# Whole 32-bit products in the first gated layer, its weight tests moved to layer h2, and the loads in another order

## The chip, the cores and the metric

The kernel runs on the 8 cores of one Trainium2 chip, one sequence of 512 rows of 128 numbers on each core. The cores share nothing in the computation; all get the same weights. The metric is the device time of the slowest core in microseconds; the median of several runs counts. TensorE (PE) multiplies, VectorE (DVE), ScalarE (ACT) and GpSimd (POOL) do the work between the products, and SyncE (SP) and ScalarE issue the loads. Each has its own queue of instructions, in order; semaphores tie them together.

## The reference

A feed-forward block (half weight), an attention block with a gated inner block, and the same feed-forward block again, each behind a layernorm:

```python
def _L0_ffn_ref(x, w1_w, w1_s, w2_w, w2_s, h1_w, h1_s, h2_w, h2_s, w3_w, w3_s):
    def _tlin(x, w, s):
        return jnp.einsum('bsi,oi->bso', x, w) * s
    h = jax.nn.silu(_tlin(x, w1_w, w1_s)) * _tlin(x, w2_w, w2_s)
    h = jax.nn.gelu(_tlin(h, h1_w, h1_s), approximate=False)
    h = jax.nn.gelu(_tlin(h, h2_w, h2_s), approximate=False)
    return _tlin(h, w3_w, w3_s)
x = x + 0.5 * _L0_ffn_ref(_layernorm(x, axis=-1), ...)   # f1 in the kernel
x = x + _L0_attn_ref(_layernorm(x, axis=-1), ...)
x = x + 0.5 * _L0_ffn_ref(_layernorm(x, axis=-1), ...)   # f2, same weights
```

w1 and w2 are 512 x 128, h1 and h2 512 x 512, w3 128 x 512, x is (8, 512, 128), all in 32-bit floats. The values of the five weights are -1, 0 and 1, but the kernel may not take that for granted.

## The kernel before

Everything stays in SBUF: each core loads x and the weights once and writes x once. The 512 rows of the sequence are two halves (j = 0, 1) of 256, the 512 hidden channels four chunks (c = 0 to 3) of 128. A product is 128 x 128 weights by 256 columns of data. The whole order is written by hand, engine by engine; `Ring` hands out PSUM banks in the order of a list of uses, and a product waits until the reader of the bank's last use is done. In the first block, f1, the products of the gated layer and of h1 and h2 go round five banks.

A product of full precision is made of cheap ones (type F32R, of reduced precision): the data is split in a high part (rounded to F32R) and a low part (what is left), and each is multiplied with the weights. That is exact only if the weights fit F32R. So for each pair of weights VectorE or ScalarE tests whether any low 16 bits are set (`dve_low_halves`, `act_low_halves`), TensorE adds up the result over the partitions (`pe_flag`), VectorE writes a flag (`dve_flag`), TensorE reads it into a register (`pe_flag_value`), and each chunk of products branches on the register (`pe_gated_by_flag`, `pe_hidden`) between the F32R copies of the weights and raw 32-bit products. h1 and h2 are loaded and tested in two pieces each (h1a, h1b, h2a, h2b). `w1`, `w2`, `h1`, `h2` are the F32R copies, `raw_...` what was loaded; `dve_weights`, `act_weights` and `weights_hi` make the copies.

The steps of f1, with their names in the profile: moments and normalisation (L150 to L187), transpose of the normalised x (`pe_xT`, L245), its high part on ScalarE (L252) and low part on VectorE (L259), gated products (L288, L289), silu on ScalarE (L296), the gate on VectorE (`dve_gated`, L318), the result's high part on ScalarE (L302) and low part on POOL, or for c = 3 on VectorE (L341), the products of h1 and h2 (`pe_hidden`, L374), their gelus (L383, L385, L398), and the output (`pe_out`, L408, of 32-bit operands w3s and hy). Then comes the attention part, whose first step on TensorE is the transpose hT (L718). `pe_keep_clock` (L688) issues products of zeros that only keep TensorE busy.

SP's queue sets the order of the loads. x and w2 are issued at once, w1 at the same time from ScalarE's queue. Each of the four pieces of h1 and h2 waits for an earlier load to land (w1, w2, h1a, h1b); from w3 on nothing waits:

```python
sp.dma_start(x[:, :, :].rearrange("p i d -> p (i d)"), x_in).then_inc(loaded["x"], 16)
sp.dma_start(raw["w2"], ffn_w12[1]).then_inc(loaded["w2"], 16)
for (name, (t, k)), landed in zip(pieces.items(), ("w1", "w2", "h1a", "h1b")):
    sp.wait_ge(loaded[landed], 16)
```

## Time and profile before

| | |
|---|---|
| runs | 153.94, 154.04, 155.38 us; median 154.04 |
| the profiled execution | 153.35 us; span of its slowest core, 6: 151.7 us |
| spans of cores 0 to 7 | 150.7, 149.8, 151.1, 151.6, 149.8, 148.2, 151.7, 147.9 us |
| busy share of the span on core 6 | PE 86%, ACT 60%, DVE 54%, POOL 23% |
| bytes read | 4.30 MB on each core, nearly all in the first 26 us |
| dearest group | L374, the products of h1 and h2 in f1 and f2: 256 rows, 34.0 us |

The profile is of one execution, on the slowest core unless another is named. Times count in us from the start of that core's span. In a row of a timeline, the number in brackets is the idle time of the engine ahead of the row, with what ended it; "issue" stands for a wait for nothing that the profile shows. A number behind x is how many instructions were merged into the row.

### The profile page before, as it was taken

What the parts mean: (1) busy time and instruction counts of PE and PEld (TensorE: products, weight loads), DVE (VectorE), ACT (ScalarE), POOL (GpSimd) and SP (SyncE); (2) the same over time, 40 slices, a digit from 0 to 9 for tenths busy, and PEclk for the clock granted to TensorE, in tenths of its full rate; (3) what the DMA queues carried; (4) which work ended last, traced back from release to release, by engine and by line L of the source; (5) the groups of instructions that cost most, each with busy time, mean ns of one, the idle gap of its engine ahead of it and who ended that gap; (6) DMA issues with size and microseconds to landing.
All of it is one profiled execution on the core that took longest, in us unless ns stands there. A gap on an engine that the chain in (4) does not pass through costs nothing.

```text
span 151.7 us, 3269 instructions; the slowest of 8 cores (147.9 to 151.7 us)
## 1 busy us (share of the span) xinstructions
PE 131.0 (86%) x923; PEld 98.9 (65%) x926; DVE 81.6 (54%) x206; ACT 91.4 (60%) x199; POOL 35.3 (23%) x65
## 2 busy tenths in 40 slices
PE   4966786999986889999999999976699967899993
PEld 1235676999963546566647655543399755899992
DVE  1489547550366949989966941014464758463011
ACT  3327795574256579849756849684352238997420
POOL 5124550000146570001413214140400113300000
PEclk9999877899999999999999999999999999999999
DMA  2685845000000000000000000000000000000002
GB/s 80 136 217 118 259 156 182 0 4 4 0 4 0 2 0 0 2 4 0 2 0 4 0 0 4 0 0 0 0 6 0 0 4 2 4 4 4 4 0 69
DMA packets 2613, 4.85 MB, mean 32 GB/s; under 512 B 672, under 2 KB 1056, under 8 KB 2592
## 3 DMA queue, kind: packets, MB, share of 16 engines
q1 hardware_dynamic: 2304, 4.30, 10.1%
q8 instruction: 14, 0.23, 0.6%
q10 hardware_dynamic: 288, 0.27, 0.6%
q14 instruction: 7, 0.06, 0.1%
HBM read 4.30 MB, written 0.26 MB: 30 GB/s over the span
## 4 chain that ended last, share of the span: by engine, by line
PE 70%; issue 9%; ACT 8%; DVE 8%; DMA 3%; DVEq 0%; POOL 0%; ACTq 0%; POOLq 0%
PE psum L374 22%; PE psum L846 9%; PE psum L408 7%; PE psum L880 6%; PE psum L806 5%; ACT wide L791 5%; PE psum L271 4%; PE psum L288 4%; DMA x<-in_x 3%; PE psum L289 2%; PE psum L779 2%; PE psum L808 2%; PE psum L729 1%; PE psum L688 1%; PE psum L909 1%
## 5 line engine op out<-in xcount | busy, mean ns | idle before, releaser
L374 PE MATMUL psum<-wide,h 128*128 128x256 f32 x256 | 34.0, 296 | 2.3 <-issue 2.3
L374 PEld LDWEIGHTS psum<-wide,h 128*128 128x128 f32 x256 | 33.1, 204 | 2.7 <-issue 2.7
L815 DVE TENSOR_REDUCE neg_max<-psum 128x1 f32<-128x384 f32 (+3 forms) x44 | 25.7, 637 | 4.4 <-PE psum L808 3.9
L857 ACT ACTIVATE place<-psum 128x512 f32<-128x512 f32 x40 | 22.4, 617 | 9.3 <-PE psum L846 8.8
L806 PE MATMUL psum<-wide,qT 128*128 128x512 f32 (+1 forms) x44 | 18.0, 426 | 0.6 <-ACT qT L785 0.4
L846 PE MATMUL psum<-qT,wide 128*128 128x384 f32 (+2 forms) x64 | 17.9, 356 | 0.3
L868 POOL TENSOR_SCALAR_AFFINE_SELECT place<-place 128x512 f32<-128x512 f32 x16 | 10.0, 635 | 35.2 <-ACT place L857 35.2
L688 PE MATMUL psum<-zero 128*128 128x512 bf16 x47 | 14.7, 443 | 2.0 <-DVE ones L1107 1.9
L178 POOL TENSOR_TENSOR ln_factor<-ln_base,exponent 128x2 f32<-128x2 f32 x8 | 5.6, 703 | 36.0 <-DVE ln_base L158 35.7
L288 PE MATMUL psum<-xT,w 128*128 128x256 f32 x32 | 9.7, 328 | 4.1 <-DVE xT L259 1.9
L398 ACT ACTIVATE hy<-psum,scales 128x256 f32<-128x256 f32 x16 | 7.6, 475 | 8.8 <-PE psum L374 8.6
L846 PEld LDWEIGHTS psum<-qT,wide 128*128 128x128 f32 x64 | 10.3, 192 | 3.1 <-issue 2.8
L416 DVE TENSOR_TENSOR x<-x,psum 128x256 f32<-128x256 f32 x6 | 2.5, 421 | 17.3 <-PE psum L408 17.3
L808 PE MATMUL psum<-mask,ident 128*128 128x128 bf16 (+2 forms) x44 | 11.2, 254 | 0.0
L391 DVE TENSOR_TENSOR wide<-g,wide 128x256 fp32r<-128x256 f32 x16 | 6.8, 424 | 7.1 <-ACT g L385 7.1
L288 PEld LDWEIGHTS psum<-xT,w 128*128 128x128 f32 x32 | 6.5, 202 | 6.3 <-issue 6.1
L688 PEld LDWEIGHTS psum<-zero 128*128 128x128 bf16 x50 | 5.4, 109 | 7.3 <-issue 5.2
L806 PEld LDWEIGHTS psum<-wide,qT 128*128 128x128 f32 x44 | 8.3, 189 | 2.6 <-issue 2.3
L383 ACT ACTIVATE wide<-psum,scales 128x256 fp32r<-128x256 f32 x16 | 7.6, 477 | 3.7 <-PE psum L374 3.1
L341 POOL TENSOR_TENSOR wide<-hf,wide 128x256 fp32r<-128x256 f32 x10 | 7.2, 734 | 10.4 <-ACT wide L302 10.3
L318 DVE SCALAR_TENSOR_TENSOR hf<-psum,scales,g 128x256 f32<-128x256 f32 x16 | 7.5, 481 | 4.0 <-ACT g L296 3.2
L880 PE MATMUL psum<-place,V 128*16 128x256 f32 (+3 forms) x144 | 9.6, 404 | 0.0
(106 smaller groups left out, 210.3 us busy)
## 6 DMA issues: line engine op xcount, KB each, us to landing
raw_h<-in_ffn_h SPq DMA_DIRECT2D x4, 512.0 KB, 6.6
place<-in_attn_w SPq DMA_DIRECT2D x2, 256.0 KB, 8.3
raw_w<-in_ffn_w ACTq DMA_DIRECT2D x1, 256.0 KB, 4.4
x<-in_x SPq DMA_DIRECT2D x1, 256.0 KB, 4.2
raw_w<-in_ffn_w SPq DMA_DIRECT2D x1, 256.0 KB, 5.4
w<-in_ffn_w SPq DMA_DIRECT2D x1, 256.0 KB, 7.6
wa<-in_attn_qkvo SPq DMA_DIRECT2D x1, 256.0 KB, 9.3
iw<-in_attn_w SPq DMA_DIRECT2D x1, 256.0 KB, 8.8
```

Of the source, the lines that this page charges most:

```text
L288: pe.matmul(bank, w[:, cols], self.b.xT[:, j, HI], start=True, stop=False)
L374: last = pe.matmul(bank, w[:, k, cols], self.b.H[:, j, src, k, dp], start=(k == 0 and dp == HI), stop=(k == KC - 1 and dp == LO))
L383: act.activation(self.b.H[:, j, 1, c, HI], bank, ACT.Gelu, scale=scale[:, c:c + 1]).then_inc(self.hi.sem, 1)
L408: last = pe.matmul(bank[:, i * P:(i + 1) * P], self.b.hy[:, j, k, i * P:(i + 1) * P], w[:, k, :], start=(k == 0 and i == 0), stop=(k == KC ...
L688: pe.matmul(psum[:, bank, :], zeros.to_broadcast([P, P]), zeros.to_broadcast([P, S]), start=True, stop=True)
L806: pe.matmul(heads, qT[:, c, i * P:(i + 1) * P], kz[:, HG * c + r0:HG * c + r0 + n, 0:width], start=True, stop=False)
L808: pe.matmul(heads[:, :, i * P:width], ident16[:, :], mask16[:, :].unsqueeze(1).to_broadcast([P, n, P]), start=False, stop=True).then_inc(X ...
L815: v.tensor_reduce(neg_max[:, c % 2, i, r0:r0 + n], seen, AX_X, ALU.max, negate=True).then_inc(X.read["dve"], 1)
L846: last = pe.matmul(bank[:, col:col + S - j * P if j != 3 else S], kz[:, HG * c + r, j * P:(j + 1) * P], qT[:, c, j * P:S], start=True, sto ...
L857: act.activation(PT[:, c % 2, u], psum[:, score_bank(n), :], ACT.Exp, scale=SCALE).then_inc(exps, 1)
L868: g.affine_select(out=view, in_=view, compare_op=ALU.is_ge, fill=0.0, base=0, pattern=[[0, HG], [1, P]], channel_multiplier=-1).then_inc(m ...
L880: last = pe.matmul(psum[SLOT * r:SLOT * r + NV, bank, first:past], V[:, j, HG * c + r, :], PT[:, c % 2, u, at + first:at + past], start=(j ...
```

## The change

The first gated layer (of f1) no longer splits x: one copy of the transposed x in 32 bits (`xTw`, in a part of `place`) is multiplied with the raw w1 and w2 in 32-bit products, one for each chunk and weight, without a branch. ScalarE copies half 0, VectorE half 1, whose transpose moves behind the first chunk's products. The F32R copies and tests of w1 and w2, which f2 still uses, move from the front to the time of layer h2, all on VectorE, and their flag is read in the attention part. ScalarE's copy of h1b goes to POOL. In the test order h1a, h1b and h2a move against the gates and low parts.

SP issues x, then w1, then w2; the pieces of h1 and h2 wait for x, w1, h1a and h1b. The loads from w3 on wait until chunks of layer h1 are filled. The warm-up has 10 products of zeros instead of 12, and those of the flag of w are gone.

The diff without the changes of names, lists and order that only follow from it:

```diff
@@ -262,6 +261,17 @@
         last.then_inc(self.ring.reader(name), 1)
 
 
+    def act_xT_whole(self, act, j):
+        name = ("xT", "a", j)
+        self.ring.wait_filled(act, name)
+        act.activation(self.b.xTw[:, j], self.ring.bank(name, SH), ACT.Copy).then_inc(self.ring.reader(name), 1)
+
+    def dve_xT_whole(self, dve, j):
+        name = ("xT", "a", j)
+        self.ring.wait_filled(dve, name)
+        self.nc.vector.tensor_copy(self.b.xTw[:, j], self.ring.bank(name, SH)).then_inc(self.ring.reader(name), 1)
+
+
     def pe_gated(self, pe, layer, j, weights, parts, chunks=range(KC)):
         self.ring.wait_read(pe, ("xT", layer, j))
         for c in chunks:
@@ -271,6 +281,14 @@
                     last = pe.matmul(bank, w[:, wp, c * P:(c + 1) * P], self.b.xT[:, j, dp],
                                      start=(n == 0), stop=(n == len(parts) - 1))
                 last.then_inc(self.ring.filled, 1)
+
+    def pe_gated_whole(self, pe, j, weights, chunks=range(KC)):
+        self.ring.wait_read(pe, ("xT", "a", j))
+        for c in chunks:
+            for kind, w in zip("au", weights):
+                bank = self.ring.pe_take(pe, ("a", kind, j, c), SH)
+                pe.matmul(bank, w[:, c * P:(c + 1) * P], self.b.xTw[:, j], start=True,
+                          stop=True).then_inc(self.ring.filled, 1)
 
     def pe_gated_by_flag(self, pe, layer, j, weights, raws, inexact, chunks=range(KC)):
         self.ring.wait_read(pe, ("xT", layer, j))
@@ -443,9 +461,8 @@
 def first_uses():
 
     ring = cycle([0, 1, 2, 3, 4])
-    uses = [(("xT", "a", 0), "dve", 5), (("xT", "a", 1), "dve", 6)]
-    for j in range(HALVES):
-        uses += gated_uses("a", j, range(KC), ring)
+    uses = [(("xT", "a", 0), "act_xT", 5)] + gated_uses("a", 0, range(XT_AFTER), ring) + [(("xT", "a", 1), "dve", 6)]
+    uses += gated_uses("a", 0, range(XT_AFTER, KC), ring) + gated_uses("a", 1, range(KC), ring)
     for layer, j in (("h1", 0), ("h1", 1), ("h2", 0)):
         uses += hidden_uses(layer, j, range(KC), ring)
     uses += hidden_uses("h2", 1, range(Y_AFTER), ring) + [(("y", 0), "dve", 5)]
@@ -483,8 +500,9 @@
 UNITS = score_units()
 NU = len(UNITS)
 
-KEEP_CLOCK = {"start": 12, "xT f": 2, "flag w": 4, "hT 0": 2, "qkv 1": 3, "hT 1": 2, "qkv 3": 5, "max": 6,
+KEEP_CLOCK = {"start": 10, "xT f": 2, "hT 0": 2, "qkv 1": 3, "hT 1": 2, "qkv 3": 5, "max": 6,
               "cT 0": 1, "wo 0": 2, "wo": 3, "xT ia": 4, "xT a": 4}
+XT_AFTER = 1
 Y_AFTER = 2
 IY_AFTER = 2
 
@@ -967,22 +980,29 @@
             M.wait_read(dve, ("wo", j))
             v.tensor_tensor(xh[j], xh[j], y2h[j], ALU.add).then_inc(x_done, 1)
 
+        W12 = (raw_w1, raw_w2)
+
         with nc.Block() as block:
             @block.sync
             def _(sp):
                 sp.dma_start(x[:, :, :].rearrange("p i d -> p (i d)"), x_in).then_inc(loaded["x"], 16)
-                sp.dma_start(raw["w2"], ffn_w12[1]).then_inc(loaded["w2"], 16)
-                for (name, (t, k)), landed in zip(pieces.items(), ("w1", "w2", "h1a", "h1b")):
+                sp.dma_start(raw_w1[:, :], ffn_w12[0]).then_inc(loaded["w1"], 16)
+                sp.dma_start(raw_w2[:, :], ffn_w12[1]).then_inc(loaded["w2"], 16)
+                for (name, (t, k)), landed in zip(pieces.items(), ("x", "w1", "h1a", "h1b")):
                     sp.wait_ge(loaded[landed], 16)
                     src = ffn_h[("h1", "h2").index(t)][:, k * HID:(k + 2) * HID]
                     sp.dma_start(raw[name], src).then_inc(loaded[name], 16)
+                A.wait_filled(sp, ("h1", 0, 2))
                 sp.dma_start(w3[:, :, :].rearrange("p k o -> p (k o)"), ffn_w3).then_inc(loaded["w3"], 16)
                 sp.dma_start(s3[:, :], ffn_s3.to_broadcast([P, D])).then_inc(loaded["s3"], 16)
                 sp.dma_start(norms[:, :], attn_norms).then_inc(loaded["norms"], 16)
+                A.wait_filled(sp, ("h1", 1, 0))
                 sp.dma_start(wa[:, :], attn_qkvo).then_inc(loaded["wa"], 16)
                 sp.dma_start(tab[:, :], tables).then_inc(loaded["tables"], 16)
+                A.wait_filled(sp, ("h1", 1, 3))
                 for n in range(2):
                     sp.dma_start(raw[f"iw{n}"], attn_w13[n]).then_inc(loaded["iw"], 16)
+                A.wait_filled(sp, ("y", 0))
                 sp.dma_start(iw2[:, :, :].rearrange("p k o -> p (k o)"), attn_w2).then_inc(loaded["iw2"], 16)
                 for j in range(HALVES):
                     C.wait_read(sp, ("y", j))
@@ -1005,10 +1025,11 @@
                 pool.wait_ge(consts, 1)
                 for j in range(HALVES):
                     ln[0].pool_factor(pool, j)
-                for name in POOL_HI:
-                    weights_hi(pool, name, g.tensor_copy, pool_hi)
-                for j in range(HALVES):
-                    f1.pool_gated(pool, j)
+                weights_hi(pool, "h1a", g.tensor_copy, pool_hi)
+                f1.pool_gated(pool, 0, [0])
+                weights_hi(pool, "h1b", g.tensor_copy, pool_hi)
+                f1.pool_gated(pool, 0, range(1, KC))
+                f1.pool_gated(pool, 1)
                 pool_constants(pool)
                 for j in range(HALVES):
                     ln[1].pool_factor(pool, j)
@@ -1034,16 +1055,12 @@
 
             @block.scalar
             def _(act):
-                act.dma_start(raw["w1"], ffn_w12[0]).then_inc(loaded["w1"], 16)
                 act.dma_start(scales[:, :, :], ffn_scales).then_inc(loaded["scales"], 16)
                 act.wait_ge(dve_consts, 1)
                 act_table(act, ACT.Silu)
-                act_weights(act, "w1")
-                act_weights(act, "w2")
-                f1.act_xT(act, "a", 0, None)
-                f1.act_xT(act, "a", 1, None)
+                f1.act_xT_whole(act, 0)
                 act.wait_ge(loaded["scales"], 16)
-                f1.act_gated(act, 0, scales[:, 0], {2: lambda: act_weights(act, "h1b")})
+                f1.act_gated(act, 0, scales[:, 0])
                 f1.act_gated(act, 1, scales[:, 0], {KC - 1: lambda: act_table(act, ACT.Gelu)})
                 act_low_halves(act, "h2b")
                 for j in range(HALVES):
@@ -1108,25 +1126,24 @@
                 dve.wait_ge(loaded["x"], 16)
                 for j in range(HALVES):
                     ln[0].dve_moments(dve, j, xh[j])
-                dve_low_halves(dve, "w1")
-                ln[0].dve_normalise(dve, 0, fb.xn[:, 0], xh[0], True).then_inc(f1.xn_ready.sem, 1)
-                dve_low_halves(dve, "w2")
-                ln[0].dve_normalise(dve, 1, fb.xn[:, 1], xh[1], True).then_inc(f1.xn_ready.sem, 1)
-                dve_flag(dve, "w")
-                f1.dve_xT(dve, "a", 0, None)
-                f1.dve_xT(dve, "a", 1, None)
+                for j in range(HALVES):
+                    ln[0].dve_normalise(dve, j, fb.xn[:, j], xh[j], True).then_inc(f1.xn_ready.sem, 1)
+                dve.wait_ge(loaded["scales"], 16)
                 dve_low_halves(dve, "h1a")
-                dve.wait_ge(loaded["scales"], 16)
                 for j in range(HALVES):
                     for c in range(KC):
                         f1.dve_gated(dve, j, c, scales[:, 1])
+                        if (j, c) == (0, XT_AFTER - 1):
+                            f1.dve_xT_whole(dve, 1)
                         if (j, c) == (0, 1):
                             dve_low_halves(dve, "h1b")
-                        if (j, c) == (0, 3):
+                        if (j, c) == (1, 0):
                             dve_flag(dve, "h1")
-                    f1.dve_gated_lo(dve, j, 3)
+                    if j == 0:
+                        f1.dve_gated_lo(dve, j, 3)
                 dve_low_halves(dve, "h2a")
-                between = {(0, 0): "h2a", (0, 1): "h2b", (1, 2): "iw0", (1, 3): "iw1"}
+                f1.dve_gated_lo(dve, 1, 3)
+                between = {(0, 0): "h2a", (0, 1): "h2b"}
                 for j in range(HALVES):
                     for c in range(KC):
                         f1.dve_h1(dve, j, c)
@@ -1134,7 +1151,12 @@
                             dve_weights(dve, between[j, c])
                     if j == 0:
                         dve_flag(dve, "h2")
-                        dve_scaled_w3(dve)
+                dve_scaled_w3(dve)
+                for name in ("w1", "w2"):
+                    dve_low_halves(dve, name)
+                for name in ("w1", "w2", "iw0", "iw1"):
+                    dve_weights(dve, name)
+                dve_flag(dve, "w")
                 f1.dve_out(dve, "y", 0, xh[0])
                 A.wait_read(dve, ("y", 0))
                 ln[1].dve_moments(dve, 0, xh[0])
@@ -1207,19 +1229,17 @@
                 pe.wait_ge(ident_ready, 1)
                 f1.pe_xT(pe, "a", 0, ident[:, :])
                 pe_keep_clock(pe, "xT f")
-                pe_flag(pe, "w")
+                pe.wait_ge(loaded["w1"], 16)
+                pe.wait_ge(loaded["w2"], 16)
+                f1.pe_gated_whole(pe, 0, W12, range(XT_AFTER))
                 f1.pe_xT(pe, "a", 1, ident[:, :])
-                pe_keep_clock(pe, "flag w")
-                inexact_w = pe_flag_value(pe, "w")
-                act_hi.wait(pe, "w2")
-                f1.pe_gated_by_flag(pe, "a", 0, (w1, w2), (raw_w1, raw_w2), inexact_w)
-                A.wait_read(pe, ("xT", "a", 0))
+                f1.pe_gated_whole(pe, 0, W12, range(XT_AFTER, KC))
+                f1.pe_gated_whole(pe, 1, W12, [0])
                 pe_flag(pe, "h1")
-                f1.pe_gated_by_flag(pe, "a", 1, (w1, w2), (raw_w1, raw_w2), inexact_w, [0, 1])
+                f1.pe_gated_whole(pe, 1, W12, [1, 2])
                 inexact_h1 = pe_flag_value(pe, "h1")
-                f1.pe_gated_by_flag(pe, "a", 1, (w1, w2), (raw_w1, raw_w2), inexact_w, [2, 3])
-                pool_hi.wait(pe, "h1a")
-                act_hi.wait(pe, "h1b")
+                f1.pe_gated_whole(pe, 1, W12, [3])
+                pool_hi.wait(pe, "h1b")
                 f1.pe_hidden(pe, "h1", 0, "a", h1, raw_h1, 0, inexact_h1)
                 pe_flag(pe, "h2")
                 f1.pe_hidden(pe, "h1", 1, "a", h1, raw_h1, 0, inexact_h1, [0, 1, 2])
@@ -1229,6 +1249,7 @@
 
                 f1.pe_hidden(pe, "h2", 0, "h1", h2, raw_h2, 1, inexact_h2)
                 f1.pe_hidden(pe, "h2", 1, "h1", h2, raw_h2, 1, inexact_h2, range(Y_AFTER))
+                pe_flag(pe, "w")
                 pe.wait_ge(w3s_ready, 1)
                 f1.pe_out(pe, "y", 0, after_h2, w3s)
                 f1.pe_hidden(pe, "h2", 1, "h1", h2, raw_h2, 1, inexact_h2, range(Y_AFTER, KC))
@@ -1240,6 +1261,7 @@
                 pe_qkv(pe, 0)
                 pe_qkv(pe, 1)
                 pe_keep_clock(pe, "qkv 1")
+                inexact_w = pe_flag_value(pe, "w")
                 pe_hT(pe, 1)
                 pe_keep_clock(pe, "hT 1")
                 for i in range(NTH, NT):
```

How the rows of TensorE stand from the first transpose on, before (a chunk: both arms of its branch; `xT` is the split data, `w` the F32R copy):

```order
L245 MATMUL psum<-ident,xn 128x128 x2
L688 MATMUL psum<-zero 128x512 x2
L664 MATMUL psum<-inexact,ones 1x1 x2
L245 MATMUL psum<-ident,xn 128x128 x2
L688 MATMUL psum<-zero 128x512 x4
L678 TENSOR_LOAD flag
L279 COMPARE_AND_BRANCH
L282 MATMUL psum<-xT,raw_w 128x256
L283 MATMUL psum<-xT,raw_w 128x256
L282 MATMUL psum<-xT,raw_w 128x256
L283 MATMUL psum<-xT,raw_w 128x256
L279 UNCONDITIONAL_BRANCH
```

and now (`place` holds the 32-bit xT):

```order
L244 MATMUL psum<-ident,xn 128x128 x2
L701 MATMUL psum<-zero 128x512 x2
L290 MATMUL psum<-place,raw_w 128x256 x2
L244 MATMUL psum<-ident,xn 128x128 x2
L290 MATMUL psum<-place,raw_w 128x256 x8
L677 MATMUL psum<-inexact,ones 1x1 x2
L290 MATMUL psum<-place,raw_w 128x256 x4
L691 TENSOR_LOAD flag
L290 MATMUL psum<-place,raw_w 128x256 x2
L379 COMPARE_AND_BRANCH
```

The eight branched chunks have become 16 single products; the register load for h1 (TENSOR_LOAD) stands ahead of the last chunk's pair.

VectorE from the moments' end to the gates, before (`raw_w` and `raw_h` rows are tests, `hf` rows gates, `wide` rows low parts):

```order
L158 TENSOR_SCALAR ln_base<-ln_mv 128x2
L642 TENSOR_REDUCE inexact<-raw_w 128x1
L187 TENSOR_SCALAR xn<-x,ln_mv,ln_factor 128x128 x2
L642 TENSOR_REDUCE inexact<-raw_w 128x1
L187 TENSOR_SCALAR xn<-x,ln_mv,ln_factor 128x128 x2
L674 TENSOR_SCALAR flag<-psum 1x1
L259 TENSOR_TENSOR xT<-psum,xT 128x256 x2
L642 TENSOR_REDUCE inexact<-raw_h 128x1
L318 SCALAR_TENSOR_TENSOR hf<-psum,scales,g 128x256 x2
L642 TENSOR_REDUCE inexact<-raw_h 128x1
L318 SCALAR_TENSOR_TENSOR hf<-psum,scales,g 128x256 x2
```

and now:

```order
L157 TENSOR_SCALAR ln_base<-ln_mv 128x2
L186 TENSOR_SCALAR xn<-x,ln_mv,ln_factor 128x128 x4
L656 TENSOR_REDUCE inexact<-raw_h 128x1
L336 SCALAR_TENSOR_TENSOR hf<-psum,scales,g 128x256
L272 COPY place<-psum 128x256
L336 SCALAR_TENSOR_TENSOR hf<-psum,scales,g 128x256
L656 TENSOR_REDUCE inexact<-raw_h 128x1
L336 SCALAR_TENSOR_TENSOR hf<-psum,scales,g 128x256 x2
L359 TENSOR_TENSOR wide<-hf,wide 128x256
L336 SCALAR_TENSOR_TENSOR hf<-psum,scales,g 128x256
L687 TENSOR_SCALAR flag<-psum 1x1
```

The tests of w1 and w2 and the flag are gone from between the normalisations, a copy of xT stands behind the first gate, and the first low part stands ahead of the flag of h1.

VectorE from h1's end to the first residual (L416), before:

```order
L391 TENSOR_TENSOR wide<-g,wide 128x256 x2
L674 TENSOR_SCALAR flag<-psum 1x1
L695 SCALAR_TENSOR_TENSOR w3s<-w,s 128x512
L391 TENSOR_TENSOR wide<-g,wide 128x256 x3
L627 CAST iw<-place 128x512
L391 TENSOR_TENSOR wide<-g,wide 128x256
L627 CAST iw<-place 128x512
L416 TENSOR_TENSOR x<-x,psum 128x256
```

and now, up to the same residual (L434):

```order
L409 TENSOR_TENSOR wide<-g,wide 128x256 x4
L708 SCALAR_TENSOR_TENSOR w3s<-w,s 128x512
L656 TENSOR_REDUCE inexact<-raw_w 128x1 x2
L644 CAST w<-raw_w 128x512 x2
L644 CAST iw<-place 128x512 x2
L687 TENSOR_SCALAR flag<-psum 1x1
L434 TENSOR_TENSOR x<-x,psum 128x256
```

The tests and copies of w1 and w2 and the copies of iw stand between the last low part of h1 and the residual.

## Rows read from the trace of the kernel before

**Rows 1.** TensorE's timeline on core 6: start, duration, instructions, idle time ahead.

```profile
11.25 0.39 PE L288 MATMUL psum<-xT,w 128*128 128x256 f32 x1
...
17.49 0.48 PE L288 MATMUL psum<-xT,w 128*128 128x256 f32 x1 [0.88 <-issue]
...
19.27 2.83 PE L374 MATMUL psum<-wide,h 128*128 128x256 f32 x16
24.01 3.49 PE L374 MATMUL psum<-wide,h 128*128 128x256 f32 x16 [1.91 <-issue]
...
27.60 9.94 PE L374 MATMUL psum<-wide,h 128*128 128x256 f32 x80
37.38 1.95 PE L408 MATMUL psum<-w3s,hy 128*128 128x128 f32 x16
...
42.86 0.38 PE L718 MATMUL psum<-ident,hn 128*128 128x128 f32 x2
```

**Rows 2.** Busy us of PE, PEld, DVE, ACT, POOL; clock, DMA share, GB/s; core 6.

```profile
16.00:17.00 1.00, 0.61 (x5) 0.41 (x4) 0.53 (x3) 0.68 (x2) 0.79 (x2) 1.00 1.08 246
22.00:23.00 1.00, 0.10 (x1) 0.00 (x0) 1.00 (x2) 1.00 (x3) 1.00 (x3) 1.00 1.06 369
25.00:26.00 1.00, 1.00 (x6) 1.00 (x6) 0.61 (x2) 0.11 (x1) 0.00 (x0) 0.50 0.07 27
```

**Rows 3.** TensorE's timeline on core 5, h1 and hT.

```profile
18.67 4.57 PE L374 MATMUL psum<-wide,h 128*128 128x256 f32 x32
...
39.42 0.38 PE L718 MATMUL psum<-ident,hn 128*128 128x128 f32 x2
```

**Rows 4.** The same of one stretch on core 5.

```profile
21.00:22.00 1.00, 1.00 (x10) 1.00 (x10) 0.75 (x2) 1.00 (x2) 1.00 (x2) 1.00 0.28 84
```

**Rows 5.** TensorE's timeline on core 3, inside h1.

```profile
24.01 2.29 PE L374 MATMUL psum<-wide,h 128*128 128x256 f32 x9 [2.63 <-issue]
```

**Rows 6.** VectorE's timeline on core 6.

```profile
5.39 0.49 DVE L150 BATCH_NORM_STATS2 ln_stats<-x 128x6 f32<-128x128 f32 x2 [3.60 <-DMA x<-in_x]
...
7.46 0.69 DVE L642 TENSOR_REDUCE inexact<-raw_w 128x1 f32<-128x512 uint16 x1
...
11.48 1.22 DVE L642 TENSOR_REDUCE inexact<-raw_h 128x1 f32<-128x1024 uint16 x1 [0.15 <-DMA raw_h<-in_ffn_h]
12.62 0.87 DVE L318 SCALAR_TENSOR_TENSOR hf<-psum,scales,g 128x256 f32<-128x256 f32 x2
13.40 1.21 DVE L642 TENSOR_REDUCE inexact<-raw_h 128x1 f32<-128x1024 uint16 x1
...
15.75 0.48 DVE L318 SCALAR_TENSOR_TENSOR hf<-psum,scales,g 128x256 f32<-128x256 f32 x1 [0.75 <-ACT g L296]
16.27 0.14 DVE L674 TENSOR_SCALAR flag<-psum 1x1 int32<-1x1 f32 x1
16.84 0.42 DVE L341 TENSOR_TENSOR wide<-hf,wide 128x256 fp32r<-128x256 f32 x1 [0.43 <-ACT wide L302]
```

**Rows 7.** DMA issues on core 6: KB each, us from issue to landing.

```profile
place<-in_attn_w SPq DMA_DIRECT2D x2, 256.0 KB, 8.3
...
x<-in_x SPq DMA_DIRECT2D x1, 256.0 KB, 4.2
raw_w<-in_ffn_w SPq DMA_DIRECT2D x1, 256.0 KB, 5.4
```

**Rows 8.** SP's queue of issues on core 6.

```profile
1.06 0.39 SPq L973 DMA_DIRECT2D x<-in_x  x1
...
5.53 7.47 SPq L978 DMA_DIRECT2D raw_h<-in_ffn_h  x4
```

**Rows 9.** DMA issues on core 5.

```profile
x<-in_x SPq DMA_DIRECT2D x1, 256.0 KB, 3.7
raw_w<-in_ffn_w SPq DMA_DIRECT2D x1, 256.0 KB, 4.0
```

**Rows 10.** TensorE's timeline on core 6, 32-bit products of 384 columns.

```profile
44.07 1.53 PE L729 MATMUL psum<-wa,hT 128*128 128x384 f32 x4 [0.39 <-ACT hT L723]
```

32 lines of the change are left out of this document (14 added, 18 removed).

## The prediction

> **What bounds the kernel now.** I read the spans of the cores first, then TensorE's timeline from the first gated layer to the attention part with the granted clock beside it, and last the engines that feed it. The end follows one instruction: the first transpose of the attention part (hT, L718). On core 6 it starts at 42.86 and the span is 151.7; on core 5 it starts at 39.42 and the span is 148.2 [rows 1, 3]. Both leave 108.8 us. So what separates the slowest core from a fast one arises before hT, and the change is worth what it does to hT's start on the slowest core.
>
> From hT backwards TensorE is the bound. At full clock 80 products of h1 and h2 take 9.94 us, 0.122 each; the 16 rows of an output take 1.95, some 0.112 from start to start [rows 1]. The 128 products of h1 and h2 and two outputs are then 15.6 + 3.6 = 19.2 us. Core 6 starts h1 at 19.27 and takes 23.6 us to hT. The 4.4 us over have two parts that can be seen: between the second and the third chunk of h1 stand 1.91 us that nothing releases ("issue"), and 16 products behind them take 3.49 us where 1.95 would do, at a granted clock of 0.50, which is the 1.2 GHz level; the 16 ahead of them lose 0.9 in the same way [rows 1, 2]. The gap is 2.63 us on core 3, and on core 5 the 32 products of the first half run through in 4.57 us [rows 3, 5]. What differs is DMA: at that moment core 5's engines are 0.28 busy, core 6's 1.06, with the loads from w3 on [rows 2, 4]. I take the gap for a fetch of TensorE's code that waits in DMA behind data. No row says so; it is the reading that fits three cores.
>
> Before h1 the layer waits for data. x is usable at 5.39; at 7.46 stands a test of w1 (L642) ahead of the first normalisation, another ahead of the second, and the gated products start at 11.25. VectorE's test of h1a starts at 11.48, released by that load, and only behind it, at 12.62, comes the first gate (L318) [rows 1, 6]. Call this point D. h1 starts 6.65 us after it.
>
> **The change part by part.**
> x first. x lands 4.2 us after its issue, with w1 beside it from another queue; w2, issued 0.4 later, trails it by 1.6 [rows 7, 8]. On core 5 x takes 3.7 and w2 trails by 0.7, which is what 256 KB cost there [rows 9]. Without w1 beside it, x gains between nothing (if latency decides) and 1.6; I take 1.0, between the two trails: x usable at 4.4.
>
> The page "DMA: Bandwidth & Descriptors" of the Trainium skill (Latency and other measured facts; Bandwidth) gives a fixed cost of some 2 us and 358 GB/s for a core, from which I estimate 2.8 us for x alone; by that x would come 0.4 earlier and the sum below would be 0.4 lower. The trace has no load as fast as that, so the 1.0 stands.
>
> h1a. It is issued when x lands, 4.4, and no longer when w1 does, 5.53; its data were there 5.9 us later [rows 6, 8]. I keep 5.9, since w1 and w2 now lie ahead of it in the same queue: 10.3. The test takes 1.22 and the gate starts 1.14 after it: D at 11.5, a gain of 1.1. The other ways to D are shorter: without the tests of w1 and w2 the normalisations end about 8.2, and the first product can start about then, with w2 landed at some 6.9 as now.
>
> From D to h1, on VectorE in its new order: gate 0.40, the copy of xT 0.42 (the length of its other passes over 256 columns, L341), gate 0.40, test of h1b 1.13, two gates 0.85, from the end of the second to the end of the low half 1.03 (16.23 to 17.26), gate 0.40, flag 0.14: 4.75 [rows 6]. Then 1.08 from the flag's end to TensorE's next product (16.41 to 17.49, the register load) [rows 1, 6]. The products are now whole 32-bit ones, and such a product is two rows (L729: four rows of 384 columns in 1.53 us, at most 0.35 from start to start, 0.23 for 256 columns; twice the 0.112 of 128 columns is 0.22) [rows 1, 10]. So each costs 0.45 and all 16 cost 7.1 us, where the 32 products that they replace cost 3.9; at the low clock double. All but the last pair lie beside VectorE's 4.75, since five PSUM banks let TensorE run two and a half chunks ahead. With 0.9 for the pair and 0.4 for the first branch of h1, h1 starts 7.1 after D: 0.45 worse than now, at 18.6 instead of 19.27. ScalarE's copies of w1, w2 and h1b disappear and take only waits away; POOL's copy of h1b, bounded by the 1.2 of the test over the same data, stands between low halves with 2 us to spare before h1.
>
> The later loads. SP now issues w3 when the third chunk of h1 is filled, when the pieces of h2, which start 1.1 us earlier, should have landed. TensorE's code ahead of h1 also loses both arms of eight branches, so the place of the gap moves on by some chunks. I take the gap as gone, with 0 to 1.9 of it left as the bounds. With no gap and denser products ahead, I take the clock as full through h1: 19.2 us, 0.4 for a branch behind the flag and 0.2 for hand-overs, 19.8 instead of 23.6, a gain of 3.8.
>
> The tests that move. Between the last low half of h1 and the first residual, VectorE gets the scaling of w3, two tests, two copies of w1 and w2, iw's two copies and a flag: at 0.4 to 0.7 each, bounded by the 1.2 of twice the data, 3.9 us. From h1's last product to that residual lie six chunks and an output on TensorE, 5.9 + 1.8 us, which hide them. What could be late is iw, which SP issues when h1's last chunk is filled. In the crowd it took 8.3 [rows 7]; alone I take x's 4.2 and 0.7 for the second half, 4.9, and it may take 6.5 before anything waits; each us over that delays the end by one. The load of the w flag stands ahead of hT's second half, where TensorE waits for VectorE anyway: 0 to 0.3, taken as 0. From hT on the rest is as before, 108.85.
>
> Sum on core 6: 18.6 + 19.8 + 108.85 = 147.25, which is 4.45 below 151.7. The profiled execution took 153.35, so 148.9 in its terms. The median of the runs shown, 154.04, lies 0.7 above it; my forecast is **149.6**.
>
> **The rivals.**
> A, the low clock: TensorE waits for banks (about 1 us before D) and for the flag (1.08), and on one core the clock falls to 0.50 around h1's start, as on core 6 now behind gaps of 0.88 and 1.91. Price: the 1.5 to 2.4 us that it costs there; 151.6. Against it: TensorE is busy for longer ahead of each wait.
> B, the gap stays: if it belongs to h1's branches and not to DMA, it only moves to a later chunk: 1.9 us, 151.5. Core 5, which has the same branches and no gap, speaks against it. The Trainium skill's page "Runtime: NRT & Kernel Launch" (Instruction fetch mechanics) speaks for it: a taken branch whose target is not among the code blocks already fetched waits for a fetch, whatever else goes on.
> C, nothing comes earlier: the same bytes fill the same engines, h1a lands when it did, D stays at 12.6 and the gap too; 0.45 is lost at the flag, about 1.2 gained in clock: 153.3, within 1%.
> D, slower: TensorE has the low clock through the whole gated layer. 16 products at 0.9 are 14.4 us; from 8.2 h1 then starts at 22.6, 3.3 later than now, and if the 23.6 us behind stay as they are, the time is 157.3. With 3.8 us to be had behind, it decides only where that gain fails too. Core 6's clock is 1.00 until 17 us, with less work on TensorE [rows 2], which speaks against it.
>
> **How the numbers follow.** Forecast 0.60, from 147.6 (h1a so early that D is set by the first product, 8.2 and the 1.3 that lie between the two now: 9.5) to 151.0; A 0.15, B 0.10, C 0.10, D 0.05. The range, 147.6 to 153.0, takes in A and B with their bounds and stops short of C and D. One per cent (1.5 us) is about what a measurement of this kernel can tell from no change. Below 152.5 lie the forecast and nearly all of A and B: faster 0.80. C and the rest of A and B: 0.14; slower, D and the worst of C: 0.06.
>
> **What would show it.** x usable near 4.4; the test of h1a released by its load near 10.3 and the first gate near 11.5; 32 rows of whole products at 0.22; h1 at 18 to 19, with no "issue" over 0.6 inside it on any core; granted clock 1.00 from h1 on; hT at about 38.5 on the slowest core and 108.85 from there to the end. I am wrong if the whole products run at the low clock, if h1a lands no earlier, or if VectorE still waits for iw when the first output is there.

## The result, and the profile after

| | before | changed |
|---|---|---|
| median of 10 runs each, side by side | 155.11 us | 149.83 us |
| the profiled execution, span of its slowest core | 153.35, 151.7 us | 149.61, 148.1 us |
| spans of the 8 cores | 147.9 to 151.7 us | 146.4 to 148.1 us |

The ratio is 0.977, with a 95% interval of 0.9715 to 0.9823: 2.3% faster, 1.8 to 2.9 by the interval. The ratios here compare undisturbed runs of both kernels alone, so they are not the ratio of the medians. The forecast was 149.6 and faster.

TensorE's timeline on core 2, the slowest after the change (line numbers are those of the changed kernel: L244 transposes x, L290 is a whole product, L392 is h1 and h2, L426 an output, L731 is hT):

```profile
6.95 0.41 PE L244 MATMUL psum<-ident,xn 128*128 128x128 f32 x2 [1.26 <-DVE xn L186]
...
7.99 1.10 PE L290 MATMUL psum<-place,raw_w 128*128 128x256 f32 x4 [0.19 <-ACT place L267]
...
9.14 1.89 PE L290 MATMUL psum<-place,raw_w 128*128 128x256 f32 x8
12.34 1.97 PE L290 MATMUL psum<-place,raw_w 128*128 128x256 f32 x8 [1.30 <-DVE hf L336]
...
17.57 1.10 PE L290 MATMUL psum<-place,raw_w 128*128 128x256 f32 x4 [1.03 <-DVE hf L336]
18.56 4.09 PE L392 MATMUL psum<-wide,h 128*128 128x256 f32 x32
22.58 0.24 PE L677 MATMUL psum<-inexact,ones 128*1 128x1 f32 x4
23.03 3.14 PE L392 MATMUL psum<-wide,h 128*128 128x256 f32 x24 [0.21 <-issue]
26.46 6.97 PE L392 MATMUL psum<-wide,h 128*128 128x256 f32 x56 [0.29 <-ACT g L403]
33.36 0.24 PE L677 MATMUL psum<-inexact,ones 128*1 128x1 f32 x4
33.53 2.05 PE L426 MATMUL psum<-w3s,hy 128*128 128x128 f32 x16
35.33 2.16 PE L392 MATMUL psum<-wide,h 128*128 128x256 f32 x16
37.33 1.95 PE L426 MATMUL psum<-w3s,hy 128*128 128x128 f32 x16
39.12 0.38 PE L731 MATMUL psum<-ident,hn 128*128 128x128 f32 x2
```

Set beside [rows 1], the gap of 1.91 inside h1 and the slow products behind it are gone: h1 starts at 18.56, hT at 39.12, 20.56 later, where core 6 took 23.6. On all eight cores this stretch is now 20.54 to 20.56. The granted clock is 1.00 on all of them up to hT; in the kernel before, seven of the eight stand at 0.50 for one or two stretches ahead of hT. The same stretch on core 6 before and on core 2 now (engines as in [rows 2]; the clock is the third number from the end):

```profile
18.00:19.00 1.00, 1.00 (x6) 1.00 (x6) 0.21 (x2) 0.98 (x3) 0.59 (x1) 0.50 0.62 241
18.00:19.00 1.00, 1.00 (x7) 0.69 (x6) 0.15 (x2) 0.64 (x2) 0.67 (x1) 1.00 0.00 0
```

VectorE on core 2 now:

```profile
4.13 0.49 DVE L149 BATCH_NORM_STATS2 ln_stats<-x 128x6 f32<-128x128 f32 x2 [2.33 <-DMA x<-in_x]
...
10.58 1.22 DVE L656 TENSOR_REDUCE inexact<-raw_h 128x1 f32<-128x1024 uint16 x1 [2.77 <-DMA raw_h<-in_ffn_h]
11.72 0.48 DVE L336 SCALAR_TENSOR_TENSOR hf<-psum,scales,g 128x256 f32<-128x256 f32 x1
...
16.53 0.14 DVE L687 TENSOR_SCALAR flag<-psum 1x1 int32<-1x1 f32 x1
...
33.05 0.76 DVE L644 CAST iw<-place 128x512 fp32r<-128x512 f32 x2 [1.46 <-DMA place<-in_attn_w]
33.73 0.14 DVE L687 TENSOR_SCALAR flag<-psum 1x1 int32<-1x1 f32 x1
35.69 0.42 DVE L434 TENSOR_TENSOR x<-x,psum 128x256 f32<-128x256 f32 x1 [1.81 <-PE psum L426]
```

VectorE still stands 2.77 us for h1a, and D follows its test as in [rows 6], but at 11.72. iw's copies wait 1.46 for their data and are done 1.8 us before the first residual can start. The loads of core 2, and one stretch in h1 (clock, DMA share and GB/s at the end of the row):

```profile
place<-in_attn_w SPq DMA_DIRECT2D x2, 256.0 KB, 3.8
x<-in_x SPq DMA_DIRECT2D x1, 256.0 KB, 3.0
```

```profile
20.00:21.00 1.00, 1.00 (x11) 1.00 (x10) 0.60 (x1) 0.99 (x5) 0.22 (x1) 1.00 0.05 16
```

x lands in 3.0 us where it took 4.2, iw in 3.8 where it took 8.3 [rows 7], and DMA is at 0.05 in h1 where it was at 1.06 [rows 2].

### The profile page after: what moved, and what is told of

The parts are those of the page before. It is cut to its first block, busy times and chain, and to the rows that moved or that the text cites. A ratio compares the mean times of both kernels' runs of the same rounds, so it can differ in the third digit from the quotient of the medians.

```text
span 148.1 us, 3254 instructions; the slowest of 8 cores (146.4 to 148.1 us)
## 1 busy us (share of the span) xinstructions
PE 129.3 (87%) x920; PEld 97.1 (66%) x920; DVE 82.1 (55%) x207; ACT 88.2 (60%) x195; POOL 36.2 (24%) x66
## 4 chain that ended last, share of the span: by engine, by line
PE 66%; issue 8%; DVE 8%; ACT 8%; DMA 6%; DVEq 0%; POOL 0%; ACTq 0%; POOLq 0%; SPq 0%
PE psum L392 17%; PE psum L859 9%; PE psum L426 8%; PE psum L819 6%; PE psum L893 6%; DMA raw_h<-in_ffn_h 4%; PE psum L281 4%; PE psum L792 3%; PE psum L290 3%; PE psum L821 2%; ACT wide L804 2%; DMA x<-in_x 2%; PE psum L306 2%; DVE hf L336 1%; PE psum L742 1%
## 5 line engine op out<-in xcount | busy, mean ns | idle before, releaser
L392 PE MATMUL psum<-wide,h 128*128 128x256 f32 x256 | 32.0, 285 | 0.8 <-issue 0.5
L392 PEld LDWEIGHTS psum<-wide,h 128*128 128x128 f32 x256 | 31.0, 191 | 1.6 <-issue 1.6
L701 PE MATMUL psum<-zero 128*128 128x512 bf16 x44 | 12.9, 418 | 2.0 <-DVE ones L1125 2.0
L416 ACT ACTIVATE hy<-psum,scales 128x256 f32<-128x256 f32 x16 | 7.6, 476 | 9.2 <-PE psum L392 8.9
L859 PEld LDWEIGHTS psum<-qT,wide 128*128 128x128 f32 x64 | 10.3, 192 | 3.4 <-issue 3.1
L290 PE MATMUL psum<-place,raw_w 128*128 128x256 f32 x32 | 8.0, 388 | 2.6 <-DVE hf L336 2.3
L314 ACT ACTIVATE g<-psum,scales 128x256 f32<-128x256 f32 x16 | 7.3, 466 | 4.4 <-PE psum L307 2.3
L434 DVE TENSOR_TENSOR x<-x,psum 128x256 f32<-128x256 f32 x6 | 2.5, 421 | 13.2 <-PE psum L426 13.2
L804 ACT ACTIVATE wide<-psum,tables 128x512 fp32r<-128x512 f32 x14 | 8.6, 713 | 1.8 <-PE psum L792 1.8
L320 ACT ACTIVATE wide<-hf 128x256 fp32r<-128x256 f32 x16 | 6.4, 411 | 4.1 <-DVE hf L336 4.0
```

The source lines that it names most:

```text
L290: pe.matmul(bank, w[:, c * P:(c + 1) * P], self.b.xTw[:, j], start=True, stop=True).then_inc(self.ring.filled, 1)
L392: last = pe.matmul(bank, w[:, k, cols], self.b.H[:, j, src, k, dp], start=(k == 0 and dp == HI), stop=(k == KC - 1 and dp == LO))
L701: pe.matmul(psum[:, bank, :], zeros.to_broadcast([P, P]), zeros.to_broadcast([P, S]), start=True, stop=True)
L804: last = act.activation(kz[:, HG * c + r], M.bank(("kT", c)), ACT.Copy, scale=rows[:, r:r + 1])
L859: last = pe.matmul(bank[:, col:col + S - j * P if j != 3 else S], kz[:, HG * c + r, j * P:(j + 1) * P], qT[:, c, j * P:S], start=True, sto ...
```

## The experiments

The ends of the eight cores differ, and the slowest counts. So this table gives, for the profiled execution of each kernel, the range over the cores: when x is usable, when h1 starts, the largest wait of TensorE inside h1 (waits under 0.35 left out), the time from h1 to hT, and hT on the last core. The ratio is to the kernel before, runs on the same chip.

| kernel | x usable | h1 | wait | h1 to hT | last hT | ratio (95%) |
|---|---|---|---|---|---|---|
| before | 4.73–5.84 | 18.5–20.5 | 0.5–2.63 | 20.6–24.1 | 42.86 | 1 |
| changed | 4.05–4.57 | 16.9–18.6 | none | 20.54–20.56 | 39.12 | 0.977 (0.9715–0.9823) |
| changed, again | 4.03–4.60 | 16.5–19.5 | none | 20.54–20.55 | 40.00 | 0.981 (0.976–0.986) |
| loads at once | 4.06–4.59 | 16.5–18.2 | 0–1.92 | 20.5–22.2 | 39.84 | 0.982 (0.977–0.987) |
| w1 beside x | 4.60–6.44 | 17.0–20.8 | none | 20.54–20.55 | 41.37 | 0.988 (0.984–0.992) |
| products twice | 4.03–4.32 | 22.2–22.5 | none | 20.3 | 42.82 | 1.011 (1.0065–1.0147) |
| before, loads wait | 4.52–6.07 | 18.4–20.9 | 0–0.79 | 20.6–20.8 | 41.63 | 0.994 (0.990–0.9975) |
| before, x first | 3.93–4.44 | 17.6–18.3 | 0–3.23 | 20.6–24.2 | 42.07 | 1.003 (0.999–1.0065) |
| products alone | 4.51–6.52 | 17.3–20.2 | 0–1.03 | 20.6–21.3 | 41.42 | 0.995 (0.991–1.000) |
| test behind gates | 4.06–4.99 | 17.4–19.9 | none | 20.54–20.56 | 40.46 | 0.985 (0.977–0.993) |
| flag read last | 4.08–4.66 | 17.1–18.4 | none | 20.04–20.05 | 38.41 | 0.979 (0.975–0.983) |
| h2b on VectorE | 4.00–4.75 | 16.5–18.7 | 0.52 | 20.57–20.58 | 39.26 | 0.981 (0.975–0.986) |
| flag last, 12 fillers | 4.11–4.66 | 16.5–18.2 | none | 20.03–20.04 | 38.28 | 0.976 (0.970–0.981) |
| all three | 4.03–5.30 | 16.5–18.7 | none | 20.1–20.7 | 39.02 | 0.976 (0.971–0.981) |

**Does the gap belong to the loads?** First from the changed kernel's side:

```diff
-                A.wait_filled(sp, ("h1", 0, 2))
...
-                A.wait_filled(sp, ("h1", 1, 0))
...
-                A.wait_filled(sp, ("h1", 1, 3))
...
-                A.wait_filled(sp, ("y", 0))
```

> The changed kernel without SyncE's four waits for chunks of h1: the loads from w3 on are issued as soon as the queue reaches them; all else is as changed. My theory (TensorE's code is fetched through DMA and waits there behind the data of these loads): an "issue" gap of 1 to 2.6 us stands again at or ahead of h1 on most cores, w1 and w2 and the last pieces of h land 1 to 3 us later, the loads of w3 take 6 to 9 us where they take 2.6 now, and the time is 151 to 152.5 where the changed kernel has 149.8. Rival one (the gap went because the gated layer lost its branches, or because they stand elsewhere): no gap over 0.6, time 149.5 to 150.2. Rival two (the waits only delay iw, whose late copies cost at the first residual): no gap, and 0.5 to 1 us less, about 149.

TensorE on core 0:

```profile
22.12 1.21 PE L392 MATMUL psum<-wide,h 128*128 128x256 f32 x8 [0.19 <-issue]
25.26 8.89 PE L392 MATMUL psum<-wide,h 128*128 128x256 f32 x72 [1.92 <-issue]
```

The gap is back, on the four cores where h1 starts by 17.7 (0.80, 1.24, 1.36 and 1.92), and that of core 0 ends last. The other four start h1 at 18.1 or later and have none over 0.3. On core 0 iw takes 8.3 us again, w3 6.0. The median is 150.62, some 0.8 over the changed kernel's: less than the theory's 1.2 at the least, and by the intervals not told apart from no cost. The rows settle the place, not the price. Then from the other side, the same four lines added to the kernel before (with VectorE's scaling of w3 and copies of iw behind the last low half of h1):

> The kernel before with SyncE's four waits for chunks of h1 ahead of the loads from w3 on (and, so that nothing stands in front of data that now come later, VectorE's scaling of w3 and copies of iw behind the last low half of h1, and a wait of ScalarE for the norm weights further on). The first gated layer is as before. My theory (the gap is a fetch of code behind data): no gap over 0.6 inside h1 on any core though all branches are there, h1 to the first transpose of the attention part (hT) 19.8 to 20.8 where core 6 had 23.6, and 2 to 3 us less than the kernel before, a ratio of 0.980 to 0.988. Rival (the gap belongs to the branches and comes whatever the loads do): gaps of 0.9 to 2.6 on most cores, ratio 0.995 to 1.005.

TensorE on core 1, the slowest:

```profile
20.88 4.10 PE L374 MATMUL psum<-wide,h 128*128 128x256 f32 x32
25.76 0.24 PE L664 MATMUL psum<-inexact,ones 128*1 128x1 f32 x4 [0.78 <-DVE inexact L642]
26.46 9.85 PE L374 MATMUL psum<-wide,h 128*128 128x256 f32 x80 [0.46 <-issue]
```

All branches of the kernel before are there, and the gap is not: 0.47 of "issue" is the most, and h1 to hT is 20.6 to 20.8 on every core. So the gap comes and goes with the loads. But the time fell by 0.6% where 1.2 to 2% were expected: here the last core is one whose x came late (6.07) and whose h1 starts at 20.9, and the clock still falls. Around h1's start, between 16 and 22.5 us, all eight cores have a stretch at 0.50, as on core 1:

```profile
18.00:19.00 1.00, 1.00 (x6) 0.99 (x6) 0.63 (x2) 0.69 (x3) 0.29 (x1) 0.50 0.15 53
```

**What do the other two parts do alone?** x, w1 and w2 in one queue, in the kernel before:

```diff
+                sp.dma_start(raw["w1"], ffn_w12[0]).then_inc(loaded["w1"], 16)
...
-                for (name, (t, k)), landed in zip(pieces.items(), ("w1", "w2", "h1a", "h1b")):
+                for (name, (t, k)), landed in zip(pieces.items(), ("x", "w1", "h1a", "h1b")):
...
-                act.dma_start(raw["w1"], ffn_w12[0]).then_inc(loaded["w1"], 16)
```

> The kernel before with x, w1 and w2 in this order in SyncE's queue, and the pieces of h waiting for x, w1, h1a and h1b, as in the changed kernel; its layer of pairs of products, its tests of w1 and w2 and its early loads from w3 on stay. My theory (x shares the engines with w1): x usable some 1 us earlier, the first gate (D) 0.7 to 2 earlier on the late cores, the gaps inside h1 stay at 0.5 to 2.6, so 0.5 to 2 us less than the kernel before, ratio 0.987 to 0.997. Rival (the latency of one load decides): x and D where they were, ratio 0.998 to 1.003.

TensorE and then a table of stretches on core 7, the slowest:

```profile
17.83 2.17 PE L374 MATMUL psum<-wide,h 128*128 128x256 f32 x16 [0.39 <-issue]
23.23 3.15 PE L374 MATMUL psum<-wide,h 128*128 128x256 f32 x16 [3.23 <-issue]
...
42.07 0.38 PE L718 MATMUL psum<-ident,hn 128*128 128x128 f32 x2
```

```profile
19.00:20.00 1.00, 1.00 (x9) 0.79 (x7) 0.00 (x0) 0.99 (x4) 0.01 (x1) 1.00 0.99 353
20.00:21.00 1.00, 0.00 (x0) 0.00 (x0) 0.74 (x2) 1.00 (x2) 1.00 (x2) 1.00 0.84 260
...
25.00:26.00 1.00, 1.00 (x7) 1.00 (x6) 0.29 (x1) 0.61 (x2) 0.00 (x0) 0.50 0.00 0
```

The theory holds up to h1, on every core: x is usable by 4.44, h1 starts by 18.3 instead of 20.5. None of it reaches the end; the ratio, 1.003, is the rival's. The earlier h1 runs into the middle of the loads, the gap on core 7 grows to 3.23, and the clock falls to 0.50 behind it. With whole products most of the gain is kept even when the loads do not wait: "loads at once" is this order of x with whole products, and it stands at 0.982. The products split as before, with both changes of the loads, were not run.

The third part, with both changes of the loads undone:

> The changed kernel with both changes of the loads undone: w1 from ScalarE's queue beside x, the pieces of h behind w1 and w2, no waits ahead of the loads from w3 on. What is left is the first layer on whole products and the tests of w1 and w2 in h2's time. My theory (the gain is the order of the loads): the normalisations end a test earlier, D stays at h1a's test, 12 to 13.5 on the late cores, 0.2 to 0.5 is lost between D and h1, gaps of 0.8 to 2 stand inside h1, and the ratio to the kernel before is 0.992 to 1.003. Rival (whole products and the missing tests are the gain): h1 at 18.6 as in the changed kernel, ratio 0.977 to 0.985.

TensorE on core 7, the slowest:

```profile
20.12 4.10 PE L392 MATMUL psum<-wide,h 128*128 128x256 f32 x32
...
26.84 8.90 PE L392 MATMUL psum<-wide,h 128*128 128x256 f32 x72 [1.03 <-issue]
```

As the theory had it: D is at 12.7 to 13.4 on the cores with late x, and 0.5% is gained. The three parts alone change the time by -0.6, +0.3 and -0.5%, together by -1.9 and -2.3% in two measurements. Alone, each leaves cores that are late for another reason: late x, the gap, late x again.

The granted clock shows a second link between the parts. How many of the eight cores have a stretch at 0.50, by place:

| kernel | first layer (8.5 to 14 us) | around h1's start (15 to 22.5) | behind the gap (23.5 to 28) |
|---|---|---|---|
| before | 4 | 4 | 2 |
| before, loads wait | 5 | 8 | 0 |
| before, x first | 0 | 5 | 2 |
| products alone | 6 | 0 | 0 |
| w1 beside x | 5 | 0 | 0 |
| loads at once | 0 | 0 | 0 |
| changed, both times | 0 | 0 | 0 |

In these profiled executions, one of each kernel, the falls around h1's start go with the split products, and those in the first layer with late x. x first and whole products together, without the waits of the loads, already keep the clock at 1.00, and give 0.982. What the clock alone is worth in time no run separates.

**What does x gain from being alone?** The changed kernel with w1 beside x:

```diff
-                sp.dma_start(raw_w1[:, :], ffn_w12[0]).then_inc(loaded["w1"], 16)
+                act.dma_start(raw_w1[:, :], ffn_w12[0]).then_inc(loaded["w1"], 16)
```

> The changed kernel with w1 issued from ScalarE's queue beside x, as the kernel before has it, and x's follower in SyncE's queue then being w2. My theory (x shares the engines with w1, and h1a is issued when x lands): x usable at 4.9 to 5.4 where it is 4.13 on the slowest core now, test of h1a and first gate 0.7 to 1.2 later, time 0.7 to 1.2 above the changed kernel, 150.5 to 151. Rival (x's landing is latency, and h1a's own transfer through the busy engines decides): x within 0.3 of now, first gate and time unchanged, 149.6 to 150.

VectorE on core 1, the slowest:

```profile
6.44 0.49 DVE L149 BATCH_NORM_STATS2 ln_stats<-x 128x6 f32<-128x128 f32 x2 [4.65 <-DMA x<-in_x]
```

x is 2.3 later there, about twice the expected. On five of the cores, though not on core 1, the clock also falls to 0.50 in the first layer (on core 5, for one, from 9.9 to 13.4). The rival falls, and the price lies above the theory's 0.7 to 1.2 us: 151.38 against 149.8, a ratio 0.7 to 1.1 points higher.

**How well are the whole products covered?**

```diff
+                pe.matmul(bank, w[:, c * P:(c + 1) * P], self.b.xTw[:, j], start=True, stop=True)
                 pe.matmul(bank, w[:, c * P:(c + 1) * P], self.b.xTw[:, j], start=True,
                           stop=True).then_inc(self.ring.filled, 1)
```

> The changed kernel with each whole 32-bit product of the first gated layer issued twice, the second over the first; the output is the same. My theory (the products lie beside VectorE's work, except the last pair ahead of h1): TensorE gets 16 products of 0.45 more, 7.1 us, of which the last pair (0.9) and the pair behind the bank that is freed last show, 0.9 to 2 us, so 150.7 to 151.8. Rival (the products are the bound of this stretch, and VectorE waits for them): the whole 7 us, about 157.

TensorE on core 5:

```profile
8.18 0.67 PE L290 MATMUL psum<-place,raw_w 128*128 128x256 f32 x2 [0.19 <-ACT place L267]
...
22.46 4.18 PE L393 MATMUL psum<-wide,h 128*128 128x256 f32 x32
```

Both sizes miss. The 32 products and the second transposes run from 8.18 to 22.46 without a wait, 0.43 a product, and h1 is 3.9 later on the last core. So some 3 of the 7 us are covered, about as much as TensorE waits in the changed kernel (1.30 and 1.03 above, and smaller ones). Single products have that margin; the theory took it for nearly twice as wide. The median, 154.91, lies 1.3 over the profiled run: in 8 of its 12 runs one core or two, not always the same, end 1.1 to 1.8 us behind the others, nearly always at a clock of 1.00. The profiled run has none of it, so what that is stays open.

**Can D come earlier still?** VectorE's tests of h1a and h1b behind the second and third gate:

```diff
-                dve_low_halves(dve, "h1a")
                 for j in range(HALVES):
...
                         if (j, c) == (0, 1):
+                            dve_low_halves(dve, "h1a")
+                        if (j, c) == (0, 2):
                             dve_low_halves(dve, "h1b")
```

> The changed kernel with VectorE's test of h1a behind the second gate and its test of h1b behind the third, so that the first gate no longer waits for h1a's landing (10.58 on the slowest core). My theory (VectorE's waiting for h1a sets D, and D sets h1): D at 9.4 to 9.6 on every core, TensorE's wait of 1.30 for a bank gone, h1 0.8 to 1.2 earlier on the late cores and as now on those whose h1a lands early, time 0.5 to 1.2 below the changed kernel, ratio 0.969 to 0.975. Rival (the test itself lies on the path wherever it stands, since the flag needs it): D earlier, h1 where it was, ratio 0.976 to 0.979.

VectorE and then TensorE on core 2:

```profile
9.94 0.48 DVE L336 SCALAR_TENSOR_TENSOR hf<-psum,scales,g 128x256 f32<-128x256 f32 x1 [1.59 <-PE psum L244]
```

```profile
14.29 0.24 PE L677 MATMUL psum<-inexact,ones 128*1 128x1 f32 x4 [0.99 <-DVE inexact L656]
...
18.01 4.10 PE L392 MATMUL psum<-wide,h 128*128 128x256 f32 x32
```

D is at 9.3 to 10.1 on six cores, but h1 follows 8.1 later and not 6.8: TensorE now waits 0.99 for the test ahead of the flag. Of these six the last starts h1 at 18.2, 0.4 earlier than in the changed kernel, and the first at 17.4, 0.5 later. On cores 5 and 6, where x is usable at 4.97 and 4.99, the clock falls to 0.50 from about 8.6 to 12.0, and h1 starts at 19.8 and 19.9. The theory fails in its price; the test lies on the path to the flag wherever it stands.

**The flag read behind the last pair.**

```diff
-                inexact_h1 = pe_flag_value(pe, "h1")
                 f1.pe_gated_whole(pe, 1, W12, [3])
+                inexact_h1 = pe_flag_value(pe, "h1")
```

> The changed kernel with the register load of h1's flag behind the last pair of whole products instead of ahead of it. My theory (the 1.03 us that TensorE stands before that pair is the register load, and the pair of 0.9 follows it in series): the wait now lies behind the pair, which runs while the flag is tested; h1 0.5 to 0.9 earlier, ratio 0.970 to 0.974. Rival (the last pair waits for its bank, which ScalarE and VectorE free late, and the load follows it whole): h1 within 0.2 of 18.55, ratio 0.975 to 0.979.

TensorE on core 2:

```profile
16.25 1.10 PE L290 MATMUL psum<-place,raw_w 128*128 128x256 f32 x4 [0.21 <-DVE hf L336]
17.89 4.09 PE L392 MATMUL psum<-wide,h 128*128 128x256 f32 x32 [0.54 <-DVE hf L336]
21.91 0.24 PE L677 MATMUL psum<-inexact,ones 128*1 128x1 f32 x4
22.08 10.17 PE L392 MATMUL psum<-wide,h 128*128 128x256 f32 x80
```

D to h1 is 6.7 on most cores instead of 6.84: 0.2 gained, nearer to the rival. But h1 to hT fell by 0.5 on every core, to 20.05, which neither theory had: the waits of 0.21 and 0.29 in the second half of h1 are gone. The time is 148.90; the ratio, 0.979, is not told apart from the changed kernel's, which was not run on that chip. I took them for banks that ScalarE frees late, and tried that, in three kernels beside the changed one on one chip.

> The changed kernel itself once more, beside the next three on one chip. Both theories: h1 to hT 20.55 on every core, 149.2 to 150.2, ratio 0.972 to 0.982.

It came out at 149.88, 20.55 on every core.

```diff
-                act_low_halves(act, "h2b")
...
                 f1.dve_gated_lo(dve, 1, 3)
+                dve_low_halves(dve, "h2b")
...
-                pe_flag(pe, "h2")
-                f1.pe_hidden(pe, "h1", 1, "a", h1, raw_h1, 0, inexact_h1, [0, 1, 2])
+                f1.pe_hidden(pe, "h1", 1, "a", h1, raw_h1, 0, inexact_h1, [0])
+                pe_flag(pe, "h2")
+                f1.pe_hidden(pe, "h1", 1, "a", h1, raw_h1, 0, inexact_h1, [1, 2])
```

> The changed kernel with the test of h2b, 1.04 us and its read-out of 0.19 on ScalarE between the gated layer and h1's first Gelu, moved to VectorE behind the last low part, and the flag's product on TensorE one chunk later. My theory (ScalarE comes late to h1, and TensorE waits for the bank that its Gelu frees: this is the part of the miss in h1 that the flag read last has taken away by the way): ScalarE's first Gelu 1 us earlier, no waits for banks in the second half of h1, h1 to hT 20.0 to 20.1 on every core, time 0.4 to 0.6 below the changed kernel beside it. Rival (the two waits belong to the flag of h2 and to its test): h1 to hT 20.3 to 20.6, time within 0.3.

VectorE and then TensorE on core 2:

```profile
25.52 0.14 DVE L687 TENSOR_SCALAR flag<-psum 1x1 int32<-1x1 f32 x1
```

```profile
26.60 6.97 PE L392 MATMUL psum<-wide,h 128*128 128x256 f32 x56 [0.51 <-ACT g L403]
```

ScalarE's first Gelu comes 2.3 after h1's start instead of 3.3, and the wait in front of the last chunk of h1 grows to 0.51. So my theory falls. "ACT g" was named as the releaser, but ScalarE had long been done. What ended last is the flag of h2: the chunk starts 0.94 after the flag's end here and 0.96 after it in the changed kernel (flag at 25.36), with the register load between. Reading h1's flag last puts VectorE half a microsecond ahead of TensorE, and this load costs little: its chunk's first weights are loaded at 25.27 there, 0.94 after the flag's end (24.33), and TensorE stands for less than 0.1. The 0.21 ahead of the second half is absent from this kernel too; why is open.

The last two kernels: the flag read last with more fillers, and that with the moved test.

```diff
-KEEP_CLOCK = {"start": 10, ...
+KEEP_CLOCK = {"start": 12, ...
```

> The changed kernel with the register load of h1's flag behind the last pair of products, and with 12 instead of 10 filler products on TensorE ahead of the first transpose. My theory (the clock falls to 0.50 in the first layer on the cores whose x comes late, behind a gap of 1.1 us and more ahead of that transpose): no core with 0.50 between 8 and 14 us, h1 to hT 20.05, time 0.7 to 1.2 below the changed kernel beside it. Rival (the fall has nothing to do with that gap, or the fillers delay the transposes): 0.4 to 0.7 below, as for the flag alone, or less.

> All three edits in one: flag of h1 read last, test of h2b on VectorE, 12 filler products. My theory: the first two shorten the same ScalarE backlog, so h1 to hT is 20.0 to 20.05 and no better than with one of them; h1 0.1 to 0.2 earlier than in the changed kernel; time 0.7 to 1.2 below the changed kernel beside it, and within 0.2 of the kernel without the moved test. Rival (the effects add): another 0.4 to 0.5 less.

The medians are 149.03 and 149.13 us, 0.85 and 0.75 under the changed kernel beside them, both in the theories' 0.7 to 1.2. The runs that the ratios compare, 148.76 to 149.25 and 148.73 to 149.50, all lie below those of the changed kernel, 149.63 to 150.51: the flag read last with 12 fillers is 0.6% under the changed kernel and 2.4% under the kernel before. The moved test adds nothing. TensorE's start on core 5 of the first, where x is usable at 4.65:

```profile
1.95 4.42 PE L701 MATMUL psum<-zero 128*128 128x512 bf16 x12 [1.95 <-DVE ones L1125]
7.48 0.41 PE L244 MATMUL psum<-ident,xn 128*128 128x128 f32 x2 [1.10 <-DVE xn L186]
```

On the cores of these two kernels where x is usable at 4.64 or later (seven), the clock is 1.00 through the first layer; of seven such cores with x first and 10 fillers four fell to 0.50. TensorE's wait ahead of its first transpose was 0.23 to 1.19 on the first seven, 1.64 to 1.99 on the four and 1.11 to 1.31 on the other three, so the theory's 1.1 us is not borne out. That speaks for the fillers where they shorten this wait; with 12 of them four cores of the kernel before fell all the same, behind waits of 1.97 to 2.49. What the fillers gain in time is not shown: the flag read last with 10 of them lies as far under the changed kernel (148.90 against 149.83), though measured on another chip.

## Why the prediction was right, and where it was wrong

**x first.** Predicted usable at 4.4, a gain of 1.0; it came at 4.13 on the slowest core and at 4.6 at the latest. x landed 3.0 us after its issue; the sum had 3.2. The estimate of 2.8 us after the Trainium skill's page "DMA: Bandwidth & Descriptors" (Latency and other measured facts; Bandwidth), more exactly 2.7, lies somewhat below that.

**D.** h1a 10.3 predicted, 10.58 measured; D 11.5 and 11.72. **D to h1**: 7.1 and 6.84. VectorE's chain took 4.95 where 4.75 was predicted, the register load 0.90 for 1.08, the last pair with its branch 1.0 for 1.3. **h1**: 18.6 and 18.56.

**The gap.** Predicted gone, and gone on all cores; the two experiments on the waits show that the loads make it. For rival B stood a rule: the Trainium skill's page "Runtime: NRT & Kernel Launch" (Instruction fetch mechanics) says that a taken branch out of the code pages at hand forces a DMA fetch before execution goes on. It does not decide between B and the forecast, as such a fetch is itself a transfer; the rows do: with the same branches the longest wait for nothing that the profile shows was, over the cores, 0.47 to 2.63 (before), up to 3.23 (x first) or at most 0.47 (loads wait), as the loads lay. That it is code that waits is still only argued: the profile counts 14 transfers on the instruction queue (0.23 MB), but ties none to the gap. And in the changed kernel the gap by itself carries little of the gain. The sum laid 3.8 of its 4.45 us on the gap and the low clock beside it; with the gap back on four cores (loads at once) the last hT is at 39.84, between the 39.12 and 40.00 of the changed kernel, as it stands on cores whose h1 starts early and the clock stays at 1.00.

**h1 to hT**, the term that was mis-sized: 19.8 predicted, 20.56 measured, +0.76. A product takes 0.124 from start to start (104 of them in 12.92 us), not 0.122: +0.3 for 128. The register load of h2's flag comes 0.29 late, and the flag of w ahead of the first output costs 0.17; neither was in the sum, as I had looked only at the load ahead of h1 and at the one ahead of hT. These three are the whole of it; the 0.6 for a branch and hand-overs was spent as foreseen.

**The moved tests and iw**: taken as hidden, and hidden with 1.8 us to spare; iw landed in 3.8 where I allowed 4.9. **From hT on**: 108.85 predicted, 109.0 measured.

**The sum** was 147.25 for the span and came out at 148.1. That the median still lies 0.2 from the forecast is chance: I added 0.7 because the median of the kernel before lay so much over its profiled run, and of the changed kernel it lies only 0.2 over.

**What the reading left out.** I took the slowest core for one with the gap, and summed there alone. Cores 0 and 2 had D at 14.0 and 13.8 and hT at 41.8 and 42.2, nearly as late, for another reason. With x's gain of 1.0 as I had it they would have ended after core 6. On them x came 1.8 and 1.6 earlier and D 2.7 and 2.1, more than on core 6 (1.2 and 1.2), and only so did the sum on one core hold, which was luck; the parts alone, which gain a quarter each or nothing, show how easily it would not have. Ahead of h1 I also read the clock on core 6 alone, where it is 1.00 until 17 us. On cores 0, 1, 2 and 4 it is at 0.50 in the first layer, and there VectorE's test of h1a is not what sets D: behind it VectorE stands 0.36 to 0.74 for products and a silu. A stretch and then VectorE's first gate on core 0 before:

```profile
12.00:13.00 1.00, 1.00 (x5) 0.64 (x3) 1.00 (x2) 0.00 (x0) 0.00 (x0) 0.50 0.79 303
14.01 0.96 DVE L318 SCALAR_TENSOR_TENSOR hf<-psum,scales,g 128x256 f32<-128x256 f32 x2 [0.68 <-PE psum L289]
```

Rival A, the low clock, did not decide in the changed kernel, but it is alive: in one run of 150.88 us core 6 shows 0.989 and the longest span.

## What to carry to other kernels

Where cores run the same program apart, make the sum on each core that is late and for each reason: a part that helps one kind of late core moves the time only as far as the next kind. Read the granted clock on every core too, and run the parts in pairs as well as alone: here two parts that were worth +0.3 and -0.5% alone gave -1.8% together. Earlier work upstream can run into transfers that it used to miss, so before a stage is moved forward, look at what the queues do at its new time, and hold back loads that nobody needs yet. When the releaser named for a wait was done long before, look for a register load: here the branch came 0.9 to 1.0 us after its flag.

## What the runs showed of the hardware

A load of 256 KB beside another one of the same size was usable at 4.5 to 6.5 us, alone in front at 3.9 to 5.3: averaged over the cores of all profiled executions 5.4 against 4.3, and on the last core of each profiled execution 5.8 to 6.5 against 4.3 to 5.3. A stall of TensorE behind nothing that the profile shows reached 3.23 us, with DMA at 353 GB/s just ahead of it and at 260 and less within it, and the granted clock was 0.50 soon after. Behind a gap of 1.92 us in the changed kernel with the loads at once it stayed at 1.00. From the end of the write of a flag to the first instruction of TensorE behind its register load passed 0.90 to 0.96 us in three kernels of the changed order.
